# Running 14 heads ahead instead of 11 in a cross-attention stage, with earlier turns of the row maxima

### What is the reference?

```python
def _L1_xattn_ref(x, context, Wq, bq, Wk, bk, Wv, bv, Wo, bo):
    q = x @ Wq.T + bq
    k = context @ Wk.T + bk
    v = context @ Wv.T + bv
    ...
    scores = jnp.einsum('bhtd,bhcd->bhtc', q, k) / jnp.sqrt(jnp.asarray(d, x.dtype))
    attn = jax.nn.softmax(scores, axis=-1)
    out = jnp.einsum('bhtc,bhcd->bhtd', attn, v)
    out = out.transpose(0, 2, 1, 3).reshape(B, T, D)
    return out @ Wo.T + bo
...
x = x + _L0_xattn_ref(_layernorm(x, axis=-1), ctx_1024, ctx_1024, _lenS2, _lenS2, L0_xattn_W, L0_xattn_b)
x = x + _L0_ffn_ref(_layernorm(x, axis=-1), L0_ffn_switch_w, ...)
x = x + _L1_xattn_ref(_layernorm(x, axis=-1), ctx_1024, L1_xattn_Wq, ...)
x = x + _L1_ffn_ref(_layernorm(x, axis=-1), L1_ffn_gate_w, ...)
```

### What was edited?

Three constants. The loops of TensorE, VectorE and ScalarE all use them. Before the first batch, 14 score products and maxima run instead of 11. In a batch, its last two heads come in steps 0 and 1 (before: its last five in steps 0 to 4), and the next batch's heads 0 to 13 in steps 4 to 17 (before: heads 0 to 10 in steps 7 to 17). The turn of this batch's second eight maxima comes at step 5 (before 7), and that of the next batch's first eight at step 14 (before 17). GpSimd's order is the same.

```diff
-        AHEAD = 11
-        MAX1, MAX0 = 7, NH + 1
+        AHEAD = 14
+        MAX1, MAX0 = 5, 14
```

### What did one profiled run look like?

One profiled execution on the slowest core, in us unless ns is written; L12 is line 12 of the kernel. 1 busy time (PEld: TensorE's weight loads), 2 busy tenths in 40 slices (PEclk: granted clock), 3 DMA queues, 4 the chain that ended last, 5 costly groups with the idle time before them and its releaser, 6 DMA issues.

```text
span 476.9 us, 9502 instructions
## 1 busy us (share of the span) xinstructions
PE 400.6 (84%) x3419; PEld 336.0 (70%) x3419; DVE 195.5 (41%) x724; ACT 185.1 (39%) x503; POOL 133.5 (28%) x238
## 2 busy tenths in 40 slices
PE   7779888799999991967549999999998788999980
PEld 4557666599999990744415778777787458999970
DVE  4324555442121210055366777788776420111210
ACT  1222333353444330233433656556565303424330
POOL 3432432103242332223101023333233210234242
PEclk9887899999999996799785999999999899999995
DMA  8995231368989995325658999999961013888723
GB/s 259 377 379 201 74 110 55 129 203 291 276 279 288 300 188 90 83 78 144 215 193 339 181 142 159 160 157 157 158 96 31 29 30 123 289 295 267 237 25 89
DMA packets 58730, 85.53 MB, mean 179 GB/s; under 512 B 21821, under 2 KB 47501, under 8 KB 53933
## 3 DMA queue, kind: packets, MB, share of 16 engines
q1 hardware_dynamic: 53532, 78.31, 59.9%
q0 software_dynamic: 4992, 6.26, 6.7%
q10 hardware_dynamic: 160, 0.37, 0.3%
HBM read 66.98 MB, written 18.86 MB: 180 GB/s over the span
## 4 chain that ended last, share of the span: by engine, by line
PE 45%; DMA 22%; DVE 9%; issue 9%; POOL 7%; SPq 3%; ACT 3%; POOLq 1%; DVEq 0%; ACTq 0%
DMA stream<-keys_rest,slot_ids 12%; PE bank L797 6%; PE bank L807 6%; PE bank L929 4%; PE bank L914 4%; PE bank L900 4%; PE bank L917 4%; DMA stream<-empty_rows 3%; POOL stream L497 3%; PE bank L702 2%; PE bank L947 2%; DMA slot_tokens<-empty_rows 2%; PE bank L662 2%; PE bank L606 2%; DVE head_max L1596 2%
## 5 line engine op out<-in xcount | busy, mean ns | idle before, releaser
L497 POOL DMA_INDIRECT stream<-keys_rest,slot_ids x36 | 52.8, 1468 | 113.7 <-DMA stream<-keys_rest,slot_ids 41.3
L797 PE MATMUL bank<-queries_rest,w 128*128 128x140 f32 x576 | 71.7, 283 | 1.3 <-DVE queries_rest L1400 1.3
L807 PE MATMUL bank<-query_split,w 128*128 128x140 f32 x576 | 72.3, 284 | 0.0
L797 PEld LDWEIGHTS bank<-queries_rest,w 128*128 128x128 f32 x576 | 69.9, 190 | 1.6 <-issue 1.6
L807 PEld LDWEIGHTS bank<-query_split,w 128*128 128x128 f32 x576 | 69.8, 190 | 0.0
L1596 DVE TENSOR_REDUCE head_max<-bank 112x1 f32<-112x375 f32 x128 | 65.6, 540 | 10.1 <-PE bank L900 9.1
L1198 ACT ACTIVATE probsT<-bank 125x336 f32<-125x336 f32 x128 | 57.2, 449 | 31.6 <-PE bank L917 29.3
L1130 ACT ACTIVATE query_split<-bank,small 128x140 f32<-128x140 f32 x144 | 45.2, 376 | 31.3 <-PE bank L797 31.1
L900 PE MATMUL bank<-key_stack,query_stack 128*112 128x375 bf16 x128 | 43.7, 359 | 6.6 <-DVE bank L1507 6.6
L917 PEld LDWEIGHTS bank<-query_stack,key_stack 128*125 128x125 bf16 x384 | 43.7, 142 | 3.4
L1412 DVE TENSOR_SCALAR keys_rest<-bank,slot_meta 70x256 f32<-70x256 f32 x36 | 15.7, 475 | 71.0 <-PE bank L815 71.0
(11 more groups left out here) (194 smaller groups left out, 574.7 us busy)
## 6 DMA issues: line engine op xcount, KB each, us to landing
w<-in_L_up SPq DMA_DIRECT2D x18, 1024.0 KB, 5.5
w<-in_L_down SPq DMA_DIRECT2D x18, 1024.0 KB, 5.6
key_stack<-key_parts SPq DMA_DIRECT2D x32, 281.2 KB, 5.8
key_parts<-key_split SPq DMA_DIRECT2D x8, 562.5 KB, 3.1
ctx<-in_ctx_rows SPq DMA_DIRECT2D x8, 384.0 KB, 10.0
key_stack<-key_parts SPq DMA_DIRECT2D x32, 93.8 KB, 6.0
query_parts<-query_split SPq DMA_DIRECT2D x8, 336.0 KB, 3.2
query_stack<-query_parts SPq DMA_DIRECT2D x32, 84.0 KB, 5.5
```

The costliest lines, as they stand in the source:

```text
L497: pool.indirect_dma_start(out=acc[k], out_offset=bass.IndirectOffsetOnAxis(ap=sid[u][:, g:g + 1], axis=0), in_=ytok[u][:, g, :], in_offset ...
L797: last = mm(bank[1 + q][:, r * CAP:(r + 1) * CAP], w1[u][:, c, f * P:(f + 1) * P], xsT[u][:, c, :], start=(c == 0), stop=(c == 1))
L807: last = mm(bank[5][:, d * CAP:(d + 1) * CAP], w2[u][:, f, d * P:(d + 1) * P], hT[:, f, :], start=(f == 0), stop=(f == FC - 1))
```

### What were the times without the change?

| | before |
|---|---|
| time, median of 3 runs (us) | 483.32 (482.09 to 483.61) |
| profiled execution, its own time (us) | 478.51 |
| its span (us) | 476.9 |
| TensorE matmul busy | 400.6 us, 84% |
| VectorE busy | 195.5 us, 41% |
| ScalarE busy | 185.1 us, 39% |
| GpSimd busy | 133.5 us, 28% |

### What was expected?

The prediction took TensorE to set the second attention's pace: 6 x 1.6 = 9.6 us more, plus 0.5 us at the start, less 0.8 us for the first freed wait, taken as 8.7 us; predicted 492.0 us, range 487.5 to 495.5.

### Did it help?

The kernel now needs 2.1% more time.

| | before | changed |
|---|---|---|
| time, median of 4 runs (us) | 483.47 (482.09 to 484.90) | 495.06 (490.28 to 499.58) |
| ratio (95% interval) | | 1.0207 (1.0109 to 1.0304) |
| profiled execution, its own time (us) | 478.51 | 499.58 |
| its span (us) | 476.9 | 498.0 |
| first score product to the last batch's scatter (us) | 249.40 to 387.84 = 138.4 | 254.25 to 408.42 = 154.2 |

The changed kernel is slower, by 11.6 us between the medians, inside the predicted range of 487.5 to 495.5 us. A ratio leaves out the runs more than 1.5% above the fastest of their kernel and the medians do not, so the two can differ a little. The profiled execution is the slowest of its four. Of its 21.1 us of extra span, 4.9 us lie ahead of the second attention, in code that the change doesn't touch (the first product starts at 254.25 instead of 249.40 us); 15.7 us lie in the stage.

What follows compares the result with a forecast made beforehand.

Steps and rivals of the forecast that it cites:

- GpSimd's queue sets the turn at step 5, not the maxima: Second attention: GpSimd, in order, stands at the previous batch's scatters until 288.45 us; parts ready near 289.85 us at best.
- About 1.6 us more per batch, 9.6 us over six: Batches 2 to 7: 1.4 us net at step 5 plus about 0.2 us for one more score product before step 14.
- A saving of about 5.5 us from seven freed waits at the batch's end: TensorE's waits for the next batch's first eight maxima, 0.77 us in the batch read, go when that turn moves to step 14.
- the best case on the other side, 478 us: VectorE's chain and scatters come about 2 us earlier against TensorE; step 5 waits for nothing, 5.5 us saved; faster: 0.07.
- the net per batch: At step 5, parts at 289.85 less TensorE's arrival at 288.4: 1.4 us more, the lost 0.77 us wait included.
- TensorE waits about 2.2 us at step 5: With the end wait gone, TensorE reaches the second maxima's turn still earlier and waits about 2.2 us for GpSimd's parts.
- The prediction's sum, 8.7 us: Whole launch: slowdown taken from 9.6 us, 0.5 us more and 0.8 us back, set a little lower for unseen overlap.
- The first three extra products, 0.5 us ahead of the first exponential: Before the first batch of the second attention: three more score products delay the first exponential by 0.5 us.

### Why was the prediction right, and where it was not?

**The main cause.** The turn of the second eight maxima was moved from step 7 to step 5, where its operand isn't there yet. GpSimd works in order, and splits these maxima only behind the two scatters that stand ahead of them in its queue; these end late because they hang on VectorE's routing chain. TensorE stands idle 1.7 us at step 5 in each of batches 2 to 7 (10.3 us in all), and a batch with the clock at full level takes 16.5 us instead of 14.95. With the turn alone put back at step 7 the kernel took 481.58 us against 481.61 us before. With the turn left at step 5 and GpSimd's split put ahead of its scatters it took 479.98 us (ratio to before 0.9968, 0.9916 to 1.0019). In the traces of both the granted clock was 1.00 over 112 us of the stage. Either edit alone removes the slowdown, so the cause is the two together: the early turn, and the queue ahead of its operand.

**That GpSimd's queue sets the turn at step 5, not the maxima: right.** The prediction read, from the kernel before, that the scatters end at 288.45 us and the five splitting steps need 1.26 us, so the parts could be there at 289.85 us at best, 1.4 us after TensorE would ask. In the changed kernel the first splitting step starts with no idle time behind the second scatter. That the maxima came earlier did nothing for this turn.

**About 1.6 us more per batch, 9.6 us over six: right.** Batches at the full clock took 16.5 us, 1.6 us more than 14.95. With TensorE kept busy through the wait all of them did, within 0.3 us.

**A saving of about 5.5 us from seven freed waits at the batch's end: this step failed by itself.** Each of these waits was 0.77 us in the batch that was read, and nearly all of it did go: from the last score products of a batch to its last value product it was 0.62 us instead of 1.42 with the second turn back at step 7. But that batch got only 0.34 us shorter, 14.61 us instead of 14.95. With 14 heads ahead two score products leave steps 2 and 3, where TensorE gains nothing by it (the turn at step 4 comes 3.69 us behind the last value product in both kernels), and go to steps 5 and 6, where the stretch from the turn at step 4 to that at step 7 grew from 2.78 to 3.09 us. The prediction had no term for this move; that it is what cost the time is read from the rows, and no run moved these two products alone. So the best case on the other side, 478 us, wasn't to be had either: with the step-5 wait taken away in two ways, the ratios to before were 1.0021 and 0.9968, and both intervals hold 1. Nor did the scatters come earlier against TensorE, as that case needs: the first starts 3.0 us behind the ranks' last product in both kernels (283.08 to 286.12 us before, 288.08 to 291.06 us after). The error stayed out of the total because the net per batch was worked out from when the parts come, not from the freed wait.

**TensorE waits about 2.2 us at step 5: too large.** It stood 1.7 us. The prediction had TensorE ask for the parts at 288.4 us, 0.15 us into the turn at step 4 and 3.84 us behind the last value product at 284.56 us. That turn and step 5's score product come first: in the changed kernel TensorE stopped at 293.02 us, 4.27 us behind the value product at 288.75 us.

**The clock: not foreseen.** Behind the step-5 wait the granted clock fell in some batches. In the changed kernel's trace, windows from the step-5 turn on (columns as in: stretch, its us, busy us and instructions of TensorE, weight loads, VectorE, ScalarE, GpSimd, granted clock, DMA share, GB/s):

```profile
294.72:299.70 4.98, 4.98 (x46) 3.89 (x47) 1.97 (x6) 1.52 (x4) 0.80 (x2) 0.66 0.37 82
312.47:317.50 5.03, 5.03 (x45) 3.73 (x46) 1.55 (x5) 1.31 (x4) 0.34 (x2) 0.66 0.35 82
330.31:335.50 5.19, 5.19 (x47) 3.91 (x48) 1.24 (x4) 1.53 (x4) 0.11 (x1) 0.67 0.43 77
348.39:353.30 4.91, 4.87 (x69) 3.93 (x73) 2.51 (x7) 2.35 (x6) 0.80 (x2) 1.00 0.49 106
364.92:369.80 4.88, 4.84 (x69) 3.90 (x73) 2.49 (x7) 2.32 (x6) 0.80 (x2) 1.00 0.42 99
```

The three with a mean of 0.66 to 0.67 spent part of the stretch at 1.2 GHz and the rest at 2.4 GHz; a score product that takes 0.33 us at the full clock took 0.52 us in them. These three batches took 17.75, 17.84 and 18.08 us instead of 16.5, together 4.1 us more. With eight spare matmuls in the wait the clock stayed at the upper level between the step-5 turns of batches 2 and 7 in both traces. Over these five batches the kernel with spare matmuls took 82.84 and 82.86 us, the changed kernel 86.72 us here and 87.06 us in another execution, and the kernel before 74.95 us (from step-7 turn to step-7 turn). So here the early turn with its wait costs 7.9 us and the lower clock 3.9 to 4.2 us on top. Another 4.0 and 4.5 us, by which the stage grew in the two traces of the changed kernel, lie ahead of these batches and behind them; they hold a further fall of the clock behind batch 7's wait in the first trace (0.66 on average over 5 us), and in the second a 2.2 us stand for a load with a lower clock behind it. What the clock is worth in the launch's time stays open: the changed kernel took 495.37 us, and the one with spare matmuls beside it 493.72 us. The prediction's sum, 8.7 us, had no term for the clock, and the medians lie 11.6 us apart. That the time still fell within the range, 0.4 us under its upper end, was luck in this respect.

The Trainium skill (TensorE: Matmul & The Clock Gate, Part 1: The HAM clock gate) says that "the default state is throttled, and activity releases the throttle". By that, a new idle stretch puts the clock at risk while useful or spare work keeps it up. The traces agree: 1.7 us of idleness was followed by a mean clock of 0.66 to 0.67 in three of these five batches though not in the other two, and 0.2 us or less, behind spare work, by 1.00 in all.

**The first three extra products, 0.5 us ahead of the first exponential: about right.** The measured difference is 0.3 us, with a 0.85 us wait for the first turn gone in return for the products. From the first score product to the first transposed one it was 6.4 us (249.40 to 255.79) before and 6.7 us (254.25 to 260.98) after.

**Missing from the sum:** the earlier products ask for the next stacks earlier. One of them stood 1.2 us for a load of the query stack (3.2 us over three in another execution), where none had before. The two score products that moved to steps 5 and 6 are missing too.

### What carries over to other kernels?

Before an operand is asked for earlier, look at what stands ahead of its producer in the producer's own in-order queue. Here the inputs came three steps earlier and the operand not at all, until the producer's order was changed as well.

A wait that is removed is not a batch that is shorter by as much. Compare the whole period, step by step: here the 0.77 us wait went, the batch gained 0.34 us, and the rest was lost where the same change had moved work from steps that gained nothing by losing it to steps that got longer by it. An idle weight load is not an idle TensorE either: 0.46 us on the one was 0.11 us on the other.

On TensorE a new idle stretch of 1.7 us in a dense loop can cost nearly as much again (here 1.2 to 1.6 us) in the clock behind it. Compare the granted clock of the stretches behind each wait, and compare stages from their own start when what lies ahead of them varies by more than the effect.

### What was not expected of the hardware?

The same 1.7 us wait was followed by a lower clock in some batches and not in others of one execution: 0.66, 0.66, 0.67, 1.00, 1.00 in one trace, and 0.65, 0.66, 1.00, 0.67, 1.00 in another. In the other trace's two batches at 1.00, TensorE had stood for a load shortly before, and the wait for the parts was shorter by as much (0.48 and 1.24 us, 0.47 and 1.25 us, not 1.7 us in one piece); in the first trace's two it was 1.68 us in one piece, so the split alone doesn't explain it, and what decides it stays open. The sixth wait, in batch 7, was followed by 0.66 in the first trace (1.84 us) and by 1.00 in the other (1.85 us). In the kernel before, with 0.77 us of idleness per batch, the clock was 1.00 from 270 to 374 us. Each of the six falls in these batches cost 1.2 to 1.6 us, a little less than the wait it followed.

GpSimd was held for about 2.3 us by the two scatters (291.06 to 293.39 us): 1.07 and 0.96 us for their issues, and 0.30 us between them. That is more than the 1.26 us of the splitting itself. The Trainium skill (DMA: Bandwidth & Descriptors, SWDGE vs HWDGE vs iDMA) states that for DMAs issued from GpSimd a core of GpSimd itself computes the descriptors in software. The trace agrees with it in so far as the next GpSimd instruction starts only when the second issue ends.
